# Self attention: value products of two units issued together, four buffers of probabilities, maxima dealt to five places of a pair

### What does this kernel compute?

```python
scores = jnp.einsum('bhqd,bhkd->bhqk', q, k) / jnp.sqrt(jnp.float32(HD))
causal = jnp.tril(jnp.ones((Tx, Tx), dtype=bool))
scores = jnp.where(causal[None, None], scores, -jnp.inf)
attn = jax.nn.softmax(scores, axis=-1)
ctx = jnp.einsum('bhqk,bhkd->bhqd', attn, v)
```

### What was edited?

`group` of TensorE goes through six pairs of units with five places each: four score pairs of the two units that come two later, then the value products of both units of the pair. The buffers of `probs` go from three to four. The fills are dealt to the 30 places by widths, in shares 3, 3, 3, 3 and 4, and the turn of the row maxima stands behind the values of the third pair (before: behind those of unit 5, which is the same unit).

```diff
-    NBUF, NMAX = 3, 3
-    LATE = 5
-    SLOT_SHARE = (2, 3, 3)
-    slot_work = [part * (x[3] + 64) for x in units for part in SLOT_SHARE]
-    head_start = 1 - slot_end[3 * LATE - 1]
+    NBUF, NMAX = 4, 3
+    PAIRS = NU // 2
+    SLOT_SHARE = (3, 3, 3, 3, 4)
+    LATE_PAIR = 2
+    LATE = 5 * LATE_PAIR + 2
+    slot_work = []
+    for p in range(PAIRS):
+        work = [units[2 * p][3] + 64, units[2 * p + 1][3] + 64]
+        slot_work += [SLOT_SHARE[x] * work[x // 2] for x in range(4)] + [SLOT_SHARE[4] * sum(work) // 2]
+    head_start = 1 - slot_end[LATE - 1]
...
-    TURN_UNIT = LATE + 2
+    TURN_UNIT = 2 * LATE_PAIR + 3
...
             def group(b, g, after):
-                for u in range(NU):
-                    for x in range(3):
-                        if x == 2:
-                            values(b, g, u)
-                            if u == LATE and after:
+                for p in range(PAIRS):
+                    for x in range(5):
+                        u = 2 * p + 2 + x // 2
+                        if x == 4:
+                            values(b, g, 2 * p)
+                            values(b, g, 2 * p + 1)
+                            if p == LATE_PAIR and after:
                                 pe.wait_ge(exp_done, b * (NG * 2 * NU) + (g * 2 * NU + 2 * TURN_UNIT + 4))
                                 turn_max(*ahead(b, g, 1))
-                        elif u < NU - 2:
-                            scores(b, g, u + 2, x, after)
+                        elif u < NU:
+                            scores(b, g, u, x % 2, after)
                         elif after:
-                            scores(*ahead(b, g, 1), u + 2 - NU, x)
-                        for k, f in by_slot[3 * u + x]:
+                            scores(*ahead(b, g, 1), u - NU, x % 2)
+                        for k, f in by_slot[5 * p + x]:
                             if after >= k:
                                 fill_max(*ahead(b, g, k), f)
```

More of the change, by code:

```diff
@@ L517, in self_attend @@
     NDIAG = sum(x[4] for x in units)
-    NBUF, NMAX = 3, 3
-    LATE = 5
-    SLOT_SHARE = (2, 3, 3)
-    slot_work = [part * (x[3] + 64) for x in units for part in SLOT_SHARE]
-    slot_end = [sum(slot_work[:k + 1]) / sum(slot_work) for k in range(3 * NU)]
-    head_start = 1 - slot_end[3 * LATE - 1]
+    NBUF, NMAX = 4, 3
[7 more added lines that the diff above has]
+        slot_work += [SLOT_SHARE[x] * work[x // 2] for x in range(4)] + [SLOT_SHARE[4] * sum(work) // 2]
+    SLOTS = len(slot_work)
+    slot_end = [sum(slot_work[:k + 1]) / sum(slot_work) for k in range(SLOTS)]
+    head_start = 1 - slot_end[LATE - 1]
     EARLY = int(NF * head_start)
-    by_slot = [[] for _ in range(3 * NU)]
+    by_slot = [[] for _ in range(SLOTS)]
     for f in range(NF):
         ahead_by = 2 if f < EARLY else 1
-        at = (f + 1) / NF + (-head_start if ahead_by == 1 else slot_end[3 * LATE - 1])
-        slot = min([k for k in range(3 * NU) if slot_end[k] >= at - 1e-9] + [3 * NU - 1])
-        by_slot[max(slot, 3 * LATE) if ahead_by == 2 else min(slot, 3 * LATE - 1)].append((ahead_by, f))
-    TURN_UNIT = LATE + 2
-    TURN_AFTER = sum(len(by_slot[3 * LATE + x]) for x in range(2))
+        at = (f + 1) / NF + (-head_start if ahead_by == 1 else slot_end[LATE - 1])
+        slot = min([k for k in range(SLOTS) if slot_end[k] >= at - 1e-9] + [SLOTS - 1])
+        by_slot[max(slot, LATE) if ahead_by == 2 else min(slot, LATE - 1)].append((ahead_by, f))
+    TURN_UNIT = 2 * LATE_PAIR + 3
+    TURN_AFTER = sum(len(by_slot[LATE + x]) for x in range(2))
     assert TURN_AFTER < EARLY
```

### What did one profiled run look like?

One profiled execution on the slowest core, in us unless ns is written; L12 is line 12 of the kernel. 1 busy time (PEld: TensorE's weight loads), 2 busy tenths in 40 slices (PEclk: granted clock), 3 DMA queues, 4 the chain that ended last, 5 costly groups with the idle time before them and its releaser, 6 DMA issues. The chain is left out here.

```text
span 1101.1 us, 18483 instructions
## 1 busy us (share of the span) xinstructions
PE 835.9 (76%) x5316; PEld 364.0 (33%) x5320; DVE 745.3 (68%) x2008; ACT 582.4 (53%) x794; POOL 323.8 (29%) x313
## 2 busy tenths in 40 slices
PE   7564299999899999999999355398888884348454
PEld 4332012333233333333332043244454452211243
DVE  5999396888788878888882225265665552238765
ACT  2111005666666656666668323085766554159684
POOL 5676001122112211122113132123332112164364
PEclk9777557999999989999999777688999687679778
DMA  6555310221122212211110246747777755321043
GB/s 211 168 161 155 121 50 31 80 79 62 63 79 81 61 55 65 82 59 63 57 40 21 96 115 140 158 136 208 212 205 199 207 190 191 124 103 38 20 138 110
DMA packets 84944, 122.04 MB, mean 111 GB/s; under 512 B 24944, under 2 KB 56048, under 8 KB 81776
## 3 DMA queue, kind: packets, MB, share of 16 engines
q1 hardware_dynamic: 79696, 112.18, 34.5%
q10 hardware_dynamic: 5152, 8.71, 2.2%
HBM read 71.89 MB, written 48.18 MB: 109 GB/s over the span
## 5 line engine op out<-in xcount | busy, mean ns | idle before, releaser
L792 ACT ACTIVATE sa_probs<-sa_st_ps 128x1024 f32<-128x1024 f32 (+3 forms) x384 | 290.3, 809 | 203.6 <-PE sa_st_ps L667 184.4
L648 PE MATMUL sa_mx_ps<-sa_k_aug,sa_q_aug 96*128 96x512 bf16 (+3 forms) x768 | 219.9, 349 | 37.8 <-DMA sa_v_aug<-v_ones 35.5
L732 DVE CUSTOM_DVE_ANT_0 sa_unused<-sa_mx_ps,sa_mask 128x512 bf16<-128x512 f32 (+3 forms) x512 | 222.1, 486 | 34.3 <-PE sa_mx_ps L648 29.6
L667 PE MATMUL sa_st_ps<-sa_q_aug,sa_k_aug 98*128 98x512 bf16 (+3 forms) x768 | 188.8, 332 | 18.7 <-ACT sa_probs L792 10.8
L835 POOL TENSOR_SCALAR_AFFINE_SELECT sa_probs<-sa_probs 128x512 f32<-128x512 f32 x128 | 81.2, 634 | 399.8 <-ACT sa_probs L792 399.3
L736 DVE TENSOR_REDUCE sa_part_max<-sa_mx_ps 128x1 f32<-128x512 f32 x256 | 165.1, 684 | 35.6 <-PE sa_mx_ps L648 33.9
L682 PE MATMUL sa_u_ps<-sa_probs,sa_v_aug 128*32 128x512 f32 (+3 forms) x1536 | 165.3, 503 | 0.1
L648 PEld LDWEIGHTS sa_mx_ps<-sa_k_aug,sa_q_aug 96*128 96x128 bf16 x768 | 70.4, 99 | 191.9 <-DVE sa_part_max L732 90.2
L1263 ACT ACTIVATE tl_probs<-tl_st_ps 77x1024 f32<-77x1024 f32 x64 | 64.9, 1014 | 76.6 <-PE tl_st_ps L1161 76.6
L667 PEld LDWEIGHTS sa_st_ps<-sa_q_aug,sa_k_aug 98*128 98x128 bf16 x768 | 61.9, 99 | 103.0 <-ACT sa_probs L792 58.2
L1121 PE MATMUL tl_w_ps<-tl_wo_f,tl_un_f 128*128 128x256 f32 x128 | 37.2, 449 | 46.3 <-POOL tl_un_f L1335 46.3
(11 more groups left out here) (137 smaller groups left out, 1118.9 us busy)
## 6 DMA issues: line engine op xcount, KB each, us to landing
u_self<-sa_u_sb ACTq DMA_DIRECT2D x32, 256.0 KB, 3.3
u_cross<-tl_u_sb SPq DMA_DIRECT2D x32, 256.0 KB, 5.3
q_parts<-pj_parts SPq DMA_DIRECT2D x8, 768.0 KB, 3.8
sa_q_aug<-q_parts SPq DMA_DIRECT2D x16, 384.0 KB
xq_parts<-tl_parts SPq DMA_DIRECT2D x8, 768.0 KB, 6.4
tl_q_aug<-xq_parts SPq DMA_DIRECT2D x16, 384.0 KB, 5.5
pj_xT<-in_xT SPq DMA_DIRECT2D x8, 512.0 KB, 4.5
sa_q_aug<-q_parts SPq DMA_DIRECT2D x16, 256.0 KB
```

The lines of the kernel that those rows point to most:

```text
L648: mm = pe.matmul(mx_ps[:, f % NMAX, at:at + w], q_aug[0:ROWS, g, h, c * P:(c + 1) * P], k_aug[0:ROWS, g, k0:k0 + w], start=True, stop=True)
L667: mm = pe.matmul(st_ps[:, x, y, 0:w], k_aug[0:ROWS + 2, g, kb * P:(kb + 1) * P], q_aug[0:ROWS + 2, g, 2 * x + y, half * TH + q0:half * TH ...
L732: last = nc.vector.tensor_tensor_reduce(unused[:, off:off + w], scores_in, mask[:, TH - w:TH], 1.0, -3.0e38, ALU.add, ALU.max, part_max[:, ...
L792: nc.scalar.activation(probs[:, u % NBUF, 2 * x:2 * x + 2, 0:w], st_ps[:, x, :, 0:w], ACT.Exp, scale=QK_SCALE).then_inc(exp_done, 1)
```

### How long did it take before?

| | |
|---|---|
| time before, median of 3 | 1102.9 us (1097.97 to 1103.95) |
| the profiled execution, its own time | 1102.86 us |
| its span | 1101.1 us |
| TensorE busy in the span | 835.9 us (76%) |
| VectorE busy | 745.3 us (68%) |
| ScalarE busy | 582.4 us (53%) |
| exponentials (L792) | 384, busy 290.3 us |
| value products (L682) | 1536, busy 165.3 us |
| score products (L667) | 768, busy 188.8 us |
| products for the maxima (L648) | 768, busy 219.9 us |

### What did the forecast say?

The prediction took TensorE to bound the self attention: about 5 us of waits a group, less 1.3 us saved and 1.5 us of old waits, 2.2 us longer, times 16 groups 35 us, hence 1138 us, range 1092 to 1168.

### What happened to the run time?

Slower: a run takes 5.1% more time than it did.

The changed kernel takes 1155.41 us, median of four runs (1155.11 to 1164.28), beside 1101.2 us before: 1.0513 times the time before, 95% interval 1.0453 to 1.0573, or 54 us more. The profiled execution took 1155.11 us, its span is 1153.4 us.

What follows compares the result with a forecast made beforehand.

Steps and rivals of the forecast that it cites:

- TensorE sets the pace: Self attention, 500 to 550 us: TensorE busy 48.99 of 50 us at full clock, VectorE 45.35, ScalarE 33.20.
- ScalarE had slack only because values stood between the score pairs: Self attention before: a value product between each unit's score pairs and the next unit's gives ScalarE slack, busy 33.20 of 50 us.
- two value products in a row pay their fixed 0.21 us once: Value products: about 0.21 us does not depend on width; paid once per two units, 96 x 0.21, about 20 us saved.
- the forecast 1.3 us: Paired value products: 1.3 us saved a group, set against the waits.
- the waits are worth 5 us a group and replace 1.5 us of old ones: Four score pairs on two score buffers: waits of about 5 us over six pairs, containing about 1.5 us of today's waits.
- forecast 1 to 1.3 each: The two pairs behind a copy of the outputs, which holds ScalarE for 1.2 us: 1 to 1.3 us lost.
- forecast 0.4: Widest units, 512-column score pairs: buffers come free at 1.6 and 2.6 us, so 0.4 us are lost.
- forecast 0.7 to 1: Where a narrow unit follows a wide one: TensorE arrives sooner, the 0.98 us exponential costs about 0.7 to 1 us.
- the fourth buffer of probabilities only makes the order possible: Buffers of probabilities: the fourth one only makes the new order possible; no gain or loss of its own was given.
- 2.2 us times 16 groups, 35 us: Whole self attention: each group 2.2 us longer, times 16 groups, 35 us.
- The way to the other side: Fills between pairs stretch, hiding exponentials, and the 20 us saving stays: about 1083 us; faster by over 0.5% given 0.16.

### Why the kernel became slower, as forecast, and which sizes were off

The main cause: with four score pairs one behind the other, TensorE fills two score buffers faster than ScalarE empties them. TensorE can write one 512-column score pair and the fill behind it every 0.65 us, an exponential of a full buffer takes 1.02 us, so the third and the fourth pair wait; during the value products that follow, ScalarE runs dry and idles 2.0 to 2.5 us in four places of six, which is not made up. A steady group, the work for one batch and one key/value head, went from 27.71 to 30.41 us. Halving the exponentials took 46 us off the changed kernel (1109.2 us) but 8 us off the kernel before (1094.5 us), and brought the steady group back to 27.7 us; that is the test, and by it 38 of the 54 us hang on the length of the exponentials. The Trainium skill says in Perfetto Trace Analysis, section Matmuls, that independent groups should rotate through PSUM banks so that the emptying of one overlaps the next group's matmuls; the trace agrees, and shows that the order counts as well as the banks: the same two buffers cost 27.71 us a group with the value products of a unit behind every two score pairs, and 30.41 us with those of two units behind every four.

- That TensorE sets the pace and that ScalarE had slack only because values stood between the score pairs: borne out, as the kernel before gained only 8 us from halved exponentials.
- That two value products in a row pay their fixed 0.21 us once: borne out in size, 1.92 us instead of 2 x 1.06 us. The Trainium skill says in TensorEngine Tiling (Array Packing), section Key Properties, that a change of the tiling mode drains TensorE, and here the values run on 32 columns of the array (128*32 in the rows), the score pairs and the fills on 128; the trace agrees in so far as that fixed part is there, and no run here separates a drain from other fixed costs. By the starts of the operations the value products gave back 0.91 us a group, less than the forecast 1.3 us. With a fill put between the two products the kernel took 1186.0 us, 31 us over the changed one, so the pairing itself helps within this order.
- That the waits are worth 5 us a group and replace 1.5 us of old ones: net of the old ones, starts behind fills and score pairs grew by 3.61 us, against the forecast 3.5. The steady sum was then 2.70 us a group, against 2.2, because the saving was smaller. That the waits came out so close is partly luck. With an eighth of the exponentials 0.53 of the 3.61 us stay, so 3.1 hang on ScalarE. Beside that run the two places behind a copy of the outputs took 1.09 and 0.19 us longer (forecast 1 to 1.3 each), the place with four pairs of 512 columns 0.90 (forecast 0.4) and the other three 0.11 to 0.53 (forecast 0.7 to 1).
- That the fourth buffer of probabilities only makes the order possible: the kernel before with that buffer alone took 1106.9 us beside 1105.5 us, no difference.
- The step that was mis-sized is the last one, 2.2 us times 16 groups, 35 us. The self attention grew by 51.3 us, 3.2 us a group: steady groups cost 2.7 us, and the first group, the two steps of the loop over batches and the last groups cost more. Sixteen times the measured 2.70 us make 43 us; the other 8 us are what those places cost beyond a steady group, and the forecast had no term for them. At the end there are no fills between the pairs. Part of the rest goes with the granted clock of TensorE, which the forecast took as full throughout: behind the first loop step it was 0.55 over 10 us in the changed kernel and 1.00 in the kernel before, and in the first interval 0.83 against 1.00, where the value products of two 512-column units took 3.49 us instead of 1.92. With half exponentials in both orders the self attention of the new one is still 12.8 us longer, and about 11 of these lie in the same places.
- The way to the other side, that fills hide the exponentials and 20 us stay: it fell. With every fill moved among the score pairs the kernel took 1155.2 us, the same: the gaps ahead of score pairs fell from 2.8 to 1.1 us a group, but the fills then wait longer for VectorE to empty their three buffers. Even with an eighth of the exponentials the changed order took 1095.9 us, no less than the old order with half of them.

Left open: the growth at the two loop steps (6.4 and 3.5 us) and at both ends was read from the traces alone; no run took the loop away or held the clock. The intervals with these steps also differ between executions of the old order: 31.66 and 32.95 us in the kernel before, 33.68 and 31.76 with the fourth buffer alone. So it is not shown how much of the 8 us the new order causes and how much the clock happened to add.

### What carries over to other kernels?

When work is put together to save a fixed cost, look at what stood between it: if it gave another engine time to empty a small ring of buffers, the longer run of writes that takes its place needs more buffers. Compare the ring with the run: two buffers that take 1.02 us each to empty carry two score pairs, not four at 0.65 us. Two rings that are fed by one engine (scores and maxima) should be fed evenly in time; a share dealt by counts over a pair doesn't help if a 2 us block in it feeds neither.

### What did the runs show of the hardware?

At a step of the loop over batches both engines pause. TensorE starts nothing for about 2.4 us, and ScalarE for longer; the timelines of TensorE and ScalarE after the change, at the first step:

```profile
301.21 0.61 PE L670 MATMUL sa_st_ps<-sa_q_aug,sa_k_aug 98*128 98x256 bf16 x2 [2.35 <-issue]
...
305.10 0.40 PE L670 MATMUL sa_st_ps<-sa_q_aug,sa_k_aug 98*128 98x128 bf16 x2 [1.58 <-ACT sa_probs L797]
...
306.49 3.22 PE L685 MATMUL sa_u_ps<-sa_probs,sa_v_aug 128*32 128x512 f32 x16
...
310.47 1.01 PE L670 MATMUL sa_st_ps<-sa_q_aug,sa_k_aug 98*128 98x512 bf16 x2
```

```profile
304.45 1.47 ACT L797 ACTIVATE sa_probs<-sa_st_ps 128x512 f32<-128x512 f32 x3 [5.25 <-issue]
...
311.52 3.77 ACT L797 ACTIVATE sa_probs<-sa_st_ps 128x1024 f32<-128x1024 f32 x4 [4.96 <-PE sa_st_ps L670]
```

"issue" is time in which the engine waited for nothing that the profile shows. The Trainium skill says in Runtime: NRT & Kernel Launch, section Instruction fetch mechanics, that a taken branch out of the loaded window has to fetch its target first; no run here shows the fetch itself.

Behind the pause the granted clock is 0.55 of full speed over 10 us, most of it at the lower of the two levels (1.2 GHz), and the paired values at 306.49 take 3.22 us where the same widths take 1.71 us elsewhere (stages: window, length, busy PE, PEld, DVE, ACT, POOL, granted clock, DMA share, GB/s):

```profile
300.00:310.00 10.00, 7.21 (x33) 2.54 (x34) 3.47 (x16) 1.85 (x4) 1.27 (x2) 0.55 0.43 132
310.00:320.00 10.00, 8.30 (x54) 3.04 (x56) 7.43 (x24) 7.53 (x9) 0.63 (x1) 0.94 0.10 38
```

The interval with this step grew from 31.66 to 38.03 us, 6.4 us where a steady one grew by 2.7. But in the profiled execution of the kernel before the clock stayed at 1.00 behind this step, though TensorE had idled 2.48 us there; only behind the second step was it as low as after the change (before: 285 to 300 and 402 to 412 us; after: 430 to 440 us, second step):

```profile
285.00:300.00 15.00, 11.16 (x86) 3.68 (x85) 9.63 (x30) 8.27 (x13) 2.54 (x4) 1.00 0.29 104
402.00:412.00 10.00, 9.41 (x49) 3.29 (x50) 6.15 (x20) 3.38 (x6) 1.27 (x2) 0.66 0.43 137
```

```profile
430.00:440.00 10.00, 8.17 (x40) 3.09 (x40) 4.89 (x19) 2.63 (x5) 1.27 (x2) 0.66 0.41 133
```

From the first score pair behind the step to the first of the next place (301.21 to 310.47 us) the changed kernel took 9.26 us and the kernel before, at full clock, 5.83. At the second step, with the same granted clock in both, it took 7.91 and 7.25 us. So much of the growth at the first step goes with the clock. The first interval shows the same: the third score pair behind the copy waits 2.08 us for ScalarE, the clock is 0.83 over 185 to 195 us (1.00 before), and the two paired values of 512 columns take 3.49 us instead of 1.92:

```profile
186.99 0.50 PE L670 MATMUL sa_st_ps<-sa_q_aug,sa_k_aug 98*128 98x384 bf16 x2 [2.08 <-ACT sa_probs L797]
...
188.62 3.49 PE L685 MATMUL sa_u_ps<-sa_probs,sa_v_aug 128*32 128x512 f32 x16
```

```profile
185.00:195.00 10.00, 7.61 (x37) 2.19 (x37) 5.59 (x19) 4.90 (x6) 0.63 (x1) 0.83 0.08 28
```
